# Attention on one core: folded weighed sums, one projection for both halves, y earlier in the unit

**Trace summary.** How to read it: one execution, slowest core, us unless ns; L and a number is a source line. 1 busy time by engine, 2 the same in 40 slices (tenths; PEclk the granted TensorE clock), 3 DMA queues, 4 the chain that set the end, 5 groups by cost and what they waited for, 6 DMA issues and landing times.

```text
span 2161.5 us, 38577 instructions
## 1 busy us (share of the span) xinstructions
PE 1935.6 (90%) x9575; PEld 961.7 (44%) x9582; DVE 1511.9 (70%) x2686; ACT 1552.9 (72%) x2406; POOL 1381.4 (64%) x824
## 2 busy tenths in 40 slices
PE   7887666299999999999999999999999999999994
PEld 4443222144444544544454454454445445444442
DVE  4459996767766776776777677677767767766676
ACT  3114444388888887888888788788878878887883
POOL 0118996257766676777667667667766766776673
PEclk9989998599999999999999999999999999999997
DMA  8000000055455444545445444544544554454443
GB/s 222 12 1 0 0 0 2 10 93 102 78 97 93 83 93 85 94 85 98 89 78 101 84 87 92 99 81 82 105 85 78 98 97 79 91 99 79 84 92 64
DMA packets 635425, 166.91 MB, mean 77 GB/s; under 512 B 631920, under 2 KB 633200, under 8 KB 635376
## 3 DMA queue, kind: packets, MB, share of 16 engines
q1 hardware_dynamic: 629824, 165.10, 40.2%
q10 hardware_dynamic: 5552, 1.20, 0.4%
HBM read 13.13 MB, written 2.10 MB: 7 GB/s over the span
## 4 chain that ended last, share of the span: by engine, by line
PE 72%; DVE 8%; issue 8%; POOL 4%; ACT 3%; SPq 2%; DMA 2%; DVEq 1%; ACTq 0%; POOLq 0%
PE ps L832 17%; PE ps L845 12%; PE ps L861 11%; PE ps L865 11%; PE ps L879 6%; PE ps L872 3%; PE ps L897 3%; PE ps L644 2%; POOL adjT L1574 2%; DVE pt L1398 2%; PE ps L886 2%; POOL tmp_d L1570 2%; DVE onorm L1409 2%; PE ps L887 1%; ACT probs L451 1%
## 5 line engine op out<-in xcount | busy, mean ns | idle before, releaser
L1386 DVE CUSTOM_DVE_ANT_0 masked<-ps,adj_mask,cur_scale 128x1024 f32<-128x1024 f32 x576 | 738.7, 1282 | 433.8 <-PE ps L832 298.4
L1619 POOL TENSOR_TENSOR d_lo<-probs,d_hi 128x1024 f16<-128x1024 f32 x288 | 615.0, 2135 | 230.8 <-ACT d_hi L460 206.3
L1611 POOL TENSOR_SCALAR zm<-zc 128x512 f32<-128x512 f32 x144 | 276.6, 1921 | 321.5 <-issue 261.7
L832 PE MATMUL ps<-ax,y_hi 128*128 (+1 forms) x1152 | 345.0, 381 | 1.9 <-ACT ax L549 1.1
L832 PE MATMUL ps<-ax,y_lo 128*128 (+1 forms) x1152 | 344.8, 381 | 0.0
L451 ACT ACTIVATE probs<-masked,neg_max 128x1024 f32<-128x1024 f32 x288 | 330.3, 1147 | 4.1
L845 PE MATMUL ps<-ident,probs 128*128 128x128 f32 x2304 | 303.4, 275 | 28.2 <-DVE pt L1398 26.1
L451 ACT ACTIVATE probs<-masked,shift 128x1024 f32<-128x1024 f32 x288 | 327.2, 1136 | 0.8 <-DVE shift L1390 0.5
L460 ACT ACTIVATE d_hi<-probs 128x1024 f16<-128x1024 f32 x288 | 304.2, 1056 | 21.7 <-issue 1.2
L845 PEld LDWEIGHTS ps<-ident,probs 128*128 128x128 f32 x2304 | 265.0, 141 | 105.2 <-DVE pt L1398 55.5
L865 PE MATMUL ps<-pt,xs 128*64 128x512 f32 x1152 | 278.4, 602 | 5.5
(11 more groups left out here) (253 smaller groups left out, 2417.1 us busy)
## 6 DMA issues: line engine op xcount, KB each, us to landing
pt_hi<-d_hi SPq DMA_TRANSPOSE x288, 3.2
pt_lo<-d_lo SPq DMA_TRANSPOSE x288, 3.3
adjT<-in_adjT SPq DMA_DIRECT2D x8, 512.0 KB, 6.7
tmp_d<-in_adj SPq DMA_DIRECT2D x8, 512.0 KB, 4.4
x_nat<-in_x SPq DMA_DIRECT2D x8, 256.0 KB, 8.0
out<-x SPq DMA_DIRECT2D x4, 512.0 KB, 4.5
mask_t<-in_HT SPq DMA_DIRECT2D x2, 256.0 KB, 4.3
w_all<-in_WhT ACTq DMA_DIRECT2D x2, 256.0 KB, 6.1
```

The costliest lines, as they stand in the source:

```text
L832: last = nc.tensor.matmul(ps[:, 2 * (t % 2) + c, :], at(y, v % 2, slice(t * P, t * P + P)), at(ax, batch_of(v, out_unit), slice(c * HALF, ...
L1386: nc.vector.tensor_tensor_reduce(out=masked[:, t % 2, :], in0=ps[:, 2 * (t % 2):2 * (t % 2) + 2, :].rearrange("p a b -> p (a b)"), in1=adj ...
L1611: g.tensor_scalar(zm[:, cc, :], zc[:, cc, :], 0.0, -0.99, ALU.min, ALU.mult).then_inc(s("zm"), 1)
L1619: g.tensor_tensor(d_lo[:, t, :], probs[:, t, :], d_hi[:, t, :], ALU.subtract).then_inc(s("d_lo"), 1)
```

**Starting point.**

| | before |
|---|---|
| median of 3 runs | 2160.45 us (2160.14 to 2160.7) |
| profiled execution | 2163.55 us, span 2161.5 us |
| TensorE matmul busy | 1935.6 us, 90% |
| ScalarE busy | 1552.9 us, 72% |
| VectorE busy | 1511.9 us, 70% |
| GpSimd busy | 1381.4 us, 64% |
| mean granted TensorE clock | 0.966 |

**Reference program.**

```python
def gat_layer(x, graph, W, b):
    h = x @ W
    s = jnp.einsum('bnd,bmd->bnm', h, h) * graph
    s = jnp.where(s == 0.0, NEG_INF, s)
    a = jax.nn.softmax(s, axis=2)
    return jnp.einsum('bnm,bmd->bnd', a, h) + b
heads = jax.vmap(lambda W, b: gat_layer(flow_x, graph, W, b))(Wh, bh)
cat = jnp.moveaxis(heads, 0, 2).reshape(B, N, H * D)
x = jax.nn.leaky_relu(cat, negative_slope=0.01)
out = gat_layer(x, graph, W_out, b_out)
return jax.nn.leaky_relu(out, negative_slope=0.01)
```

**Change tried.** The first half's weighed sum is folded to 64 rows by VectorE (`fold_sum`), with ScalarE copying the lower block out first; the second half's is made by node quarters, so that it needs no folding. The two halves then lie side by side in 512 columns, with one node quarter of each in rows 0 to 63 and another in rows 64 to 127. There is one `normalise`, one `repeat_inverse` of four transposes (the inverses are written 64 times by `invert`) and one `project` of two matmuls with 64 rows of contraction, in two row groups, into banks 6 and 7. y of the next unit is made at steps 0 and 2 instead of 3 and 7, its first high half is taken by VectorE instead of ScalarE, and the first two parts of the weighed sum both stand at step 7. In the output layer one batch is turned back per unit, and the end is reordered accordingly. GpSimd runs both halves of `leaky` after `sum_parts`.

```diff
 ACT
             def take_sum(v, cc):
-                act.wait_ge(s("pv"), 4 * (2 * v + cc) + 12)
-                act.wait_ge(s("normed"), 2 * v + cc + 1)
-                act.activation(osum[:, cc, :], ps[:, 6, :], ACT.Copy).then_inc(s("osum"), 1)
+                act.wait_ge(s("pv"), 8 * v + 4 * cc + 12)
+                act.nop(nofuse=True)
+                if cc == 0:
+                    act.activation(low_sum[F:P, :], ps[F:P, 6, :], ACT.Copy).then_inc(s("osum"), 1)
+                else:
+                    act.wait_ge(s("normed"), v + 1)
+                    act.nop(nofuse=True)
+                    act.activation(osum[:, QUART:HALF], ps[:, 6, 0:QUART], ACT.Copy).then_inc(s("osum"), 1)
...
             def unit(v, first=False, last=False, out_unit=False, h_batch=None, prev_out=None, next_out=None, back=None):
...
+                    if t == 3 and not last:
+                        take_y(v + 1, 1)
+                    if t == 4 and not first:
+                        take_sum(v - 1, 1)
...
+                    if t == 6 and not first:
+                        take_proj(v - 1, prev_out)
                     if t < 7:
                         exp(v, t + 1)
                     elif not last:
                         exp(v + 1, 0)
+                    if t == 0 and not first:
+                        take_sum(v - 1, 0)
 PE
             def weigh(v, cc, part, out_unit):
                 if part == 0:
-                    pe.wait_ge(s("osum"), 2 * v + cc + 1)
+                    pe.wait_ge(s("osum"), 3 * v + 2 * cc + 1)
                     if cc == 0:
+                        pe.wait_ge(s("z"), v + 1)
...
-                    for i in range(2):
-                        last = nc.tensor.matmul(ps[i * F:i * F + F, 6, :], xs[:, 2 * part + i, :], pt[:, 2 * part + i, :], start=(part == 0), stop=(part == 3), skip_group_check=True)
+                    for m in (2 * part, 2 * part + 1):
+                        for g in range(2):
+                            last = nc.tensor.matmul(ps[g * F:g * F + F, 6, 0:QUART], xs[:, m, :], pt[:, m, g * QUART:g * QUART + QUART], start=(m == 0), stop=(m == T - 1), skip_group_check=True)
...
-            def repeat_inverse(v, cc):
-                pe.wait_ge(s("rinv"), 2 * v + cc + 3)
+            def repeat_inverse(v):
+                pe.wait_ge(s("rinv"), 2 * v + 4)
                 for i in range(4):
-                    last = nc.tensor.transpose(ps[:, 7, i * P:i * P + P], rinv[:, 4 * cc + i:4 * cc + i + 1].to_broadcast([P, P]), ident[:])
+                    last = nc.tensor.transpose(ps[:, 7, i * P:i * P + P], rinv[:, i * P:i * P + P], ident[:])
...
-            def project(v, cc, out_unit):
-                pe.wait_ge(s("normed"), 2 * v + cc + 3)
+            def project(v, out_unit):
+                pe.wait_ge(s("normed"), v + 2)
...
-                nc.tensor.matmul(ps[:, 7, :], (fold if out_unit else w2)[:], onorm[:], start=True, stop=True).then_inc(s("projected"), 1)
+                for g in range(2):
+                    rows = slice(g * F, g * F + F)
+                    last = nc.tensor.matmul(ps[:, 6 + g, :], (fold if out_unit else w2)[rows, :], onorm[rows, :], start=True, stop=True)
+                last.then_inc(s("projected"), 1)
...
 unit:
-                    if t >= 6:
-                        weigh(v, 0, t - 6, o)
+                    if t == 7:
+                        weigh(v, 0, 0, o)
+                        weigh(v, 0, 1, o)
...
+                    if t == 0 and not last:
+                        pe.wait_ge(s("y_out"), 2 * v + 2)
+                        if not first:
+                            pe.wait_ge(s("z"), v)
+                        make_y(v + 1, 0, next_out)
+                    if t == 2 and not last:
+                        pe.wait_ge(s("y_out"), 2 * v + 3)
+                        make_y(v + 1, 1, next_out)
...
+                        repeat_inverse(v - 1)
                     if t == 5 and not first:
...
+                        project(v - 1, prev_out)
 DVE
             def invert(v, cc):
                 dve.wait_ge(s("probs"), 8 * v + 4 * cc + 6)
-                nc.vector.reciprocal(rinv[:, 4 * cc:4 * cc + 4], sums[:, 4 * cc:4 * cc + 4]).then_inc(s("rinv"), 1)
+                where = rinv[:].rearrange("p (c i g f) -> p c g i f", c=2, g=2, f=F)[:, cc]
+                total = sums[:, 4 * cc:4 * cc + 4].rearrange("p (g i) -> p g i", g=2)
+                nc.vector.reciprocal(where, total.unsqueeze(3).to_broadcast([P, 2, 2, F])).then_inc(s("rinv"), 1)
+            def fold_sum(v):
+                dve.wait_ge(s("osum"), 3 * v + 2)
+                dve.wait_ge(s("normed"), v + 1)
+                for g in range(2):
+                    cols = slice(g * QUART, g * QUART + QUART)
+                    last = nc.vector.tensor_tensor(osum[g * F:g * F + F, 0:QUART], ps[0:F, 6, cols], low_sum[F:P, cols], ALU.add)
+                last.then_inc(s("osum"), 1)
...
             def take_y(v, cc):
+                if cc == 0:
...
+                    nc.vector.tensor_copy(at(y_hi, v % 2, half), ps[:, 7, :]).then_inc(s("y_hi"), 1)
...
 unit:
+                    if t == 0 and not first:
+                        fold_sum(v - 1)
+                    if t == 1 and not last:
                         take_y(v + 1, 0)
+                    if t == 2 and not first:
+                        invert(v - 1, 1)
+                    if t == 3 and not last:
+                        take_y(v + 1, 1)
                     if t >= BY_DMA:
                         copy(v, t)
-                    if t == 1 and not first:
-                        normalise(v - 1, 0)
-                    if t == 5 and not first:
-                        normalise(v - 1, 1)
+                    if t == 4 and not first:
+                        normalise(v - 1)
```

More of the change, by code:

```diff
@@ L41 @@
 HALF = 512
+QUART = 256
 WCOL = 2 * P + 2
@@ L171, in residual_graph_layers @@
         sums = sb("sums", [P, T])
-        rinv = sb("rinv", [P, T])
+        rinv = sb("rinv", [P, HALF])
         cur_scale = sb("cur_scale", [P, 1])
-        osum = sb("osum", [P, 2, HALF])
+        osum = sb("osum", [P, HALF])
         onorm = sb("onorm", [P, HALF])
+        low_sum = sb("low_sum", [P, HALF])
         w2 = sb("w2", [P, P])
         zc = sb("zc", [P, 2, HALF])
-        zm = sb("zm", [P, 2, HALF])
+        zm = sb("zm", [P, HALF])
         cat = sb("cat", [P, HEADS, N])
@@ L470, in take_sum, with take_proj @@
             def take_sum(v, cc):
-                act.wait_ge(s("pv"), 4 * (2 * v + cc) + 12)
-                act.wait_ge(s("normed"), 2 * v + cc + 1)
-                act.activation(osum[:, cc, :], ps[:, 6, :], ACT.Copy).then_inc(s("osum"), 1)
-            def take_proj(v, cc, out_unit):
-                act.wait_ge(s("projected"), 2 * v + cc + 2)
-                act.wait_ge(s("cat"), 2 * v + cc + 1)
+                act.wait_ge(s("pv"), 8 * v + 4 * cc + 12)
[6 more added lines that the diff above has]
+                    act.activation(osum[:, QUART:HALF], ps[:, 6, 0:QUART], ACT.Copy).then_inc(s("osum"), 1)
+            def take_proj(v, out_unit):
+                act.wait_ge(s("projected"), v + 2)
+                act.wait_ge(s("cat"), 2 * v + 2)
                 act.nop(nofuse=True)
                 if out_unit:
-                    act.activation(zc[:, cc, :], ps[:, 7, :], ACT.Identity, scale=z_scale[:], bias=b_out[:]).then_inc(s("z"), 1)
+                    act.activation(zc[:].rearrange("p c (g n) -> p g c n", g=2), ps[:, 6:8, :].rearrange("p g (c n) -> p g c n", c=2), ACT.Identity, scale=z_scale[:], bias=b_out[:]).then_inc(s("z"), 1)
                 else:
-                    act.activation(zc[:, cc, :], ps[:, 7, :], ACT.Identity, scale=1.0 / XS, bias=bh[:, bass.ds(v % HEADS, 1)]).then_inc(s("z"), 1)
+                    act.activation(zc[:].rearrange("p c (g n) -> p g c n", g=2), ps[:, 6:8, :].rearrange("p g (c n) -> p g c n", c=2), ACT.Identity, scale=1.0 / XS, bias=bh[:, bass.ds(v % HEADS, 1)]).then_inc(s("z"), 1)
             def take_y(v, cc):
@@ L506, in take_back, with unit @@
                 act.activation(x2[:, b], ps[:, 7, :].bitcast(FP16), ACT.Copy).then_inc(s("h_x2"), 1)
-            def unit(v, first=False, last=False, out_unit=False, h_batch=None, prev_out=None, next_out=None, back=()):
+            def unit(v, first=False, last=False, out_unit=False, h_batch=None, prev_out=None, next_out=None, back=None):
                 prev_out = out_unit if prev_out is None else prev_out
                 for t in range(T):
-                    for t_back, b in back:
-                        if t == t_back + 1:
-                            take_back(b)
+                    if t == 4 and back is not None:
+                        take_back(back)
                     if t < BY_DMA:
                         hi(v, t)
[L516 to L530, removed]
+                    if t == 3 and not last:
+                        take_y(v + 1, 1)
+                    if t == 4 and not first:
```

(153 more changed lines are left out.)

**After the run.** New time over old: 1.0105, so slower.

The changed kernel takes 2183.95 us (2181.25 to 2184.79) against 2160.57 us: ratio 1.0105, 95% interval 1.0087 to 1.0122. It is 23 us slower. The forecast was 2074 us.

The account below looks back on a forecast made before the run. The prediction took TensorE to bound the kernel: 1.7 us removed less 0.5 us given back is 1.2 us a unit, times 72 is 86 us, so 2160 - 86 = 2074 us, range 2035 to 2125.

Parts of the forecast that it names:

- TensorE bounds the kernel.: In the sampled 100 us of the attention TensorE is busy for 97.21 us at granted clock 1.00, ScalarE 80.23, VectorE 67.14.
- Removed, 1.7 us a unit: TensorE's stream in each unit loses one of two projections (0.86 us), four of eight inverse transposes (0.44), small waits (0.4).
- small waits: Waits around the second projection in each unit should go too, estimated at 0.4 us.
- the two projections overlap in two row groups: The projection's saving of 0.86 us a unit holds only if its two matmuls of 64 rows overlap; no row showed it.
- Given back: New costs in each unit from ScalarE's copy, VectorE's fold and its y work: 0.5 us off the 1.7 us removed.
- 0.3 us of new wait: Before the sum by nodes, copy and fold are only partly hidden by TensorE's y matmul and score tile, about 1.3 us.
- 0.2 us on VectorE: Cost put on VectorE in each unit, which also takes over a high half of y (0.69 us).
- The rival: VectorE's fold and y work delay masks and sums; TensorE waits 2 us or more a unit, about 2203 us; slower 0.11.
- 72 equal units: Each unit, a head of a batch, takes 22.68 us; the saving of 1.2 us was multiplied by 72.
- The net of 1.2 us a unit: Per unit, 1.7 us removed less 0.5 us given back; times 72 it is 86 us.

**Why the prediction was wrong.**

Main cause. The kernel came out slower, 2183.95 us, because the change took 80 us of busy time from TensorE and gave it 98 us of new idle time. Most of that is one chain. The inverses are written 64 times by a reciprocal over 256 elements, 1.745 us where it was 0.17 us. ScalarE's next exponential overwrites the row sums and waits for it, 2.3 us. So ScalarE is late for the copy of the first half's weighed sum, and TensorE waits for VectorE's fold of it, 1.5 us in each of 61 units, 92.0 us in all. With a narrow reciprocal and a copy that spreads it, nothing else changed, the kernel took 2106.7 us instead of 2184, ratio 0.9741 to the kernel before. With the wide reciprocal kept, and only the wait of ScalarE for it taken away by a second set of row sums, it took 2127.5 us, and the wait for the fold fell to 40.0 us, as far as with the narrow one; the 21 us between these two kernels lie around the head projections and in the output layer. With the wide reciprocal and ScalarE's wait kept, and copy and fold cut to a few columns (most of that sum is then left out), it took 2124.3 us. So in plain units the size of the instruction mattered through who waited for it, and only with the copy and the fold behind that wait: nearly as wide reciprocals added to the kernel before, where nothing is folded, made ScalarE wait 95.2 us and cost 0.16%.

Second cause. In the eight units that multiply a batch's concatenated heads by the output layer's weights (`make_h`, the head projection), ScalarE's copies of that projection were put behind the copy of a sum that ends later; TensorE waits about 2.1 us there. After four of these waits the granted clock fell from 1.00 to 0.50 (1.2 GHz) for some 3 us, which cost 1.7 us each. With this order put back alone, these waits and the falls of the clock were gone in the seven such units in the layer of heads, and the kernel took 2163.0 us, ratio 0.9997: this one line of order is worth 21 us, about as much as the whole loss. With both mended it took 2090.5 us, 3.4% under the kernel before.

The steps of the prediction, one by one:

- "TensorE bounds the kernel." Right: it was busy for 97.21 of 100 us in the attention, and the losses show as its waits, but for the 6.7 us at the lower clock.
- Removed, 1.7 us a unit: one projection (0.86), four transposes (0.44), small waits (0.4). Right in total, by two errors that cancel. TensorE's busy time fell by 80.2 / 72 = 1.11 us a unit rather than 1.3: the two projections of 64 rows take 1.06 us together, not 0.86, and part of the head projections ran at the lower clock. The small waits that went, mostly those for VectorE's copies, were 0.6 us a unit rather than 0.4 (46 us in all).
- That the two projections overlap in two row groups was the open condition. It holds: together they take 1.06 us, where two of 128 rows took 1.72. The Trainium skill, "TensorE: Matmul & The Clock Gate", section "Why this matters for your kernels", says that matmuls of under 128 rows, sliced so that they lie in distinct row groups, run concurrently; the trace agrees, with 1.06 us for the pair, 0.2 us over a single one. The trace before could have shown it: in the layer ahead of the attention, four fp32 matmuls of 64 rows by 512 columns in two row groups end after 1.99 us, where one alone of 128 rows takes 0.86.
- Given back, "0.3 us of new wait" at the fold "and 0.2 us on VectorE": this step failed. TensorE's waits in the attention after the change sum to 146 us, 2.0 us a unit, and 92.0 us of them are at the fold. The term left out, put at nothing without a reason, was the reciprocal: 0.17 us for 4 elements before, 1.745 us for the 256 that the diff writes. With it narrow, the wait for the fold was 40.5 us, 0.6 us a unit, still twice what was put for it, so that term was too small as well.
- The rival, VectorE's fold and y work making masks and sums late so that TensorE waits 2 us or more, came true in its direction and in the amount of waiting, but not by its mechanism: the source was VectorE's reciprocal, and ScalarE passed it on. Its time of 2203 us was 19 us too high.
- The units with a head projection were not looked at. The sum took 72 equal units, and in eight of them ScalarE has more to copy, in an order that the change turned round.

The net of 1.2 us a unit was thus near what the change gives without these two faults, 1.1 us: a plain unit then takes 21.6 us instead of 22.68, and the kernel 2090.5 us, where 2074 us was forecast. Some luck is in that, since errors either way in its terms cancel.

Not settled: with both faults mended 40.5 us of wait for the fold are left in the trace, and no run took them away. Their cause is open. The change also moved ScalarE's copy of the first half's sum behind an exponential of 1.13 us, where it had stood ahead of it, and in the changed kernel the copy starts 1.1 us after the sum has ended; no run put it back. Narrow reciprocal, second set of sums and cut fold each bring a plain unit to about 21.6 us alone, and no run put two of these three together. Why the clock fell after four waits of 2.1 us at the head projection and not after the other three in the layer of heads (2.10, 2.10 and 1.76 us) isn't known.

**What to carry to other kernels.**

When a diff writes the output of an iterated operation such as a reciprocal through a broadcast, price it by the elements written, not by the time of the small one; compute few and copy. Where all engines run in order, a longer instruction costs by who waits for it next: follow the semaphore from it to the bounding engine, and see whether the new dependency there still has slack. Check the order of work in the rare units too; here the order in eight of 72 was worth about as much as the whole loss, by the waits and by the lower clock after some of them.

**What the runs showed of the hardware.**

VectorE's reciprocal costs per element far more than a copy: 1.745 us for 256 elements per partition, 1.695 us for 248, 0.17 us for 4, so (1.745 - 1.695) / 8 = 6.25 ns for each, against 0.689 us / 512 = 1.35 ns in a copy of 512 elements out of PSUM, 4.6 times as much. The Trainium skill, "VectorE: DVE Perf Modes", section "First, the fixed hardware budget", says that Reciprocal runs by hardware iterative-divide operations with a repeat count of 8, not by Newton-Raphson; it gives no time there, and no run here shows the repeat count.

A wait of 2.1 us cost TensorE more than itself here, in some cases: after such a wait the granted clock fell to 0.50 (1.2 GHz) for some 3 us in four of the seven head-projection intervals in the layer of heads, and stayed at 1.00 in the other three, after waits of 2.10, 2.10 and 1.76 us; the four were 1.7 us longer (30.66 against 28.98 us). With ScalarE's order put back, which took these waits away, it stayed at 1.00 in all seven.

Splitting the sum by nodes into twice as many matmuls of 256 columns, with twice the weight loads, cost nothing: half of it ends after 1.95 us, against 1.94 us.
